# Both ends of a DLRM tower on one core: the last tile's pairs moved by TensorE, another order of turns, and turns of the identity ahead of the first look-ups

**Profile.** One profiled execution on the slowest core, in us unless ns is written; L12 is line 12 of the kernel. 1 busy time (PEld: TensorE's weight loads), 2 busy tenths in 40 slices (PEclk: granted clock), 3 DMA queues, 4 the chain that ended last, 5 costly groups with the idle time before them and its releaser, 6 DMA issues.

```text
span 417.0 us, 14831 instructions
## 1 busy us (share of the span) xinstructions
PE 359.8 (86%) x6278; PEld 341.4 (82%) x6278; DVE 230.0 (55%) x698; ACT 156.0 (37%) x415; POOL 279.7 (67%) x290
## 2 busy tenths in 40 slices
PE   0777755997999899999998999899998999898687
PEld 0676654897999899979997998799987988787676
DVE  6557278683767478637763784557664853110010
ACT  2322434342534344344433542445234434262222
POOL 6777776777777777777777777777777777712000
PEclk9998968999999999999999999999999999899655
DMA  7964584355535354436453545354544433312000
GB/s 175 223 171 129 143 241 112 87 134 131 113 86 134 107 117 99 127 91 138 98 133 84 139 89 143 89 130 103 130 102 115 112 85 95 98 33 55 7 0 0
DMA packets 36013, 45.88 MB, mean 110 GB/s; under 512 B 17910, under 2 KB 28093, under 8 KB 35948
## 3 DMA queue, kind: packets, MB, share of 16 engines
q1 hardware_dynamic: 26907, 26.44, 22.8%
q0 software_dynamic: 9040, 18.50, 21.7%
HBM read 38.09 MB, written 6.82 MB: 108 GB/s over the span
## 4 chain that ended last, share of the span: by engine, by line
PE 75%; DMA 8%; issue 6%; DVE 4%; ACT 2%; POOL 2%; SPq 2%; ACTq 0%; POOLq 0%
PE look_ps L533 32%; PE gram_ps L552 15%; PE turn_ps L516 7%; PE shared_ps L559 6%; PE shared_ps L560 6%; PE shared_ps L561 6%; DMA stage<-in_W_top 3%; DMA rows<-in_tbl,idx 2%; DVE masks L785 2%; PE shared_ps L602 2%; POOL rows L498 2%; DMA ids_b<-in_ids_t 1%; DVE table_lo L771 1%; DMA products<-gram 1%; DMA out_y<-whole 1%
## 5 line engine op out<-in xcount | busy, mean ns | idle before, releaser
L498 POOL DMA_INDIRECT rows<-in_tbl,idx x278 | 276.4, 994 | 88.2 <-issue 78.5
L785 DVE TENSOR_SCALAR masks<-ids_b,row_no 125x256 fp32r<-125x256 int32 x610 | 188.3, 376 | 62.7 <-PE look_ps L533 55.5
L533 PE MATMUL look_ps<-masks,table_hi 125*128 125x256 f32 x610 | 169.3, 309 | 23.2 <-DVE table_lo L771 13.2
L533 PE MATMUL look_ps<-masks,table_lo 125*128 125x256 f32 x610 | 159.8, 293 | 1.0 <-issue 1.0
L533 PEld LDWEIGHTS look_ps<-masks,table_hi 125*128 125x128 f32 x610 | 122.6, 201 | 27.8 <-DVE masks L785 11.7
L533 PEld LDWEIGHTS look_ps<-masks,table_lo 125*128 125x128 f32 x610 | 123.2, 202 | 0.0
L552 PE MATMUL gram_ps<-xt 128*26 128x26 f32 x4096 | 67.4, 219 | 17.3 <-issue 14.4
L552 PEld LDWEIGHTS gram_ps<-xt 128*26 128x26 f32 x4096 | 62.5, 148 | 23.4 <-issue 16.4
L664 ACT COPY xt<-turn_ps 128x512 f32<-128x512 f32 (+2 forms) x82 | 42.8, 526 | 26.4 <-PE turn_ps L516 26.3
L516 PE MATMUL turn_ps<-ident,rows 128*128 128x128 f32 x278 | 46.4, 285 | 5.9 <-DMA rows<-in_tbl,idx 4.7
L674 ACT COPY xt<-look_ps 128x128 f32<-128x128 f32 x138 | 30.0, 270 | 49.6 <-PE look_ps L533 45.1
(11 more groups left out here) (54 smaller groups left out, 248.8 us busy)
## 6 DMA issues: line engine op xcount, KB each, us to landing
ids_b<-in_ids_t SPq DMA_DIRECT2D x69, 125.0 KB
products<-gram SPq DMA_DIRECT2D x15, 416.0 KB
rows<-in_tbl,idx POOLq DMA_INDIRECT x278
xt<-in_tbl SPq DMA_DIRECT2D x4, 560.0 KB
stage<-in_tbl SPq DMA_DIRECT2D x3, 448.0 KB
dense_x<-in_dense_t SPq DMA_DIRECT2D x8, 128.0 KB, 3.5
early<-in_tbl SPq DMA_DIRECT2D x2, 448.0 KB
stage<-in_w1z SPq DMA_DIRECT2D x1, 768.0 KB
```

The source lines that it names most:

```text
L498: pool.indirect_dma_start(rows[:, m % RING, k, :], None, tables[f], bass.IndirectOffsetOnAxis(ap=idx[:, t % 4, f:f + 1], axis=0),).then_in ...
L533: last = nc.tensor.matmul(look_ps[:, v % 2, 0:HS], (table_hi, table_lo)[part][:, table_at[f] + e * PART[f] + k, :], masks[:, m % MASKS, k, :],
L785: last = nc.vector.tensor_scalar(masks[:, m % MASKS, k, :], ids_b[:, v % IDS, :], row_no[:, row_kind[LOOKED[f]], at:at + 1], None, ALU.is_ ...
```

**Timings so far.**

| | before |
|---|---|
| median of 3 runs | 417.73 us (415.0 to 417.76) |
| profiled execution | 418.95 us, span 417.0 us |
| PE busy | 359.8 us (86%) |
| POOL busy | 279.7 us (67%) |
| DVE busy | 230.0 us (55%) |
| ACT busy | 156.0 us (37%) |
| DMA packets | 45.88 MB, mean 110 GB/s |

**Reference program.**

```python
e = jnp.stack([tbl_0[ids[:, 0]], ..., tbl_25[ids[:, 25]]], axis=1)   # (2048, 26, 128), float32
combined = jnp.concatenate([e, r_dense_x[:, None, :]], axis=1)
interact = jnp.einsum('bfd,bgd->bfg', combined, combined)
z = interact[:, _TRIU_I, _TRIU_J]                                    # 351 pairs of each sample
h = jnp.concatenate([z, r_dense_x], axis=1)                          # 479 wide
h = jnp.maximum(h @ W_top1 + b_top1, 0.0)                            # 512
h = jnp.maximum(h @ W_top2 + b_top2, 0.0)                            # 256
return h @ W_top3                                                    # (2048, 1)
```

**Patch.** At the end the last half becomes one pass of 256 columns. The pairs of the last tile no longer go through DRAM: `move_pairs` multiplies `gram` in SBUF by shifted identities (`mover`) into PSUM, and `upper_shifted` and `split_shifted` split from there. The dense part of all four blocks of layer 1 and three quarters of layer 2 are issued ahead, and layers 5 and 6 of the half before stand ahead of the last tile's products. At the start, tables 7 and 8 arrive in other buffers, their loads stand ahead of the next loads of ids, turns follow each look-up from the second on, and the empty layer slots of the first half are used otherwise. Ahead of the first six look-ups TensorE turns the identity 48, 20, 16, 16, 12 and 8 times into a PSUM tile that nothing reads.

```diff
+BUSY = [48, 20, 16, 16, 12, 8]
 MASKS = 3
-ROOM_OF = {7: 5, 8: 6}
+ROOM_OF = {7: 0, 8: 1}
+IN_XT = 6
 BEFORE_WEIGHTS = 4
-UPPER_AT = {0: [2], 1: [3], 2: [4], 3: [5]}
-LOWER_AT = {(0, 0): [1], (1, 0): [2], (2, 0): [3], (3, 0): [4], (4, 0): [5], (5, 1): [6, 7, 8]}
+UPPER_AT = {("L", 0): 2, ("L", 1): 3, ("L", 2): 4, ("L", 3): 5, ("T", 3): 6, ("L", 5): 7, ("T", 5): 8}
+LOWER_AT = {(0, 0): 1, (1, 0): 2, (2, 0): 3, (3, 0): 4, (4, 0): 5, (4, 1): 6, (5, 0): 7, (5, 1): 8}
...
     for n in range(FIRST):
         yield "L", n, 0
         yield "L", n, 1
-        if n not in (2, 4):
+        if n > 0:
...
-    between = [[("G", a, r) for r in range(ROUNDS)] + pairs(), layer(0), layer(1), turn(b, 0), layer(2), turn(b, 1),
-               layer(3), turn(b, 2), layer(4) + turn(b, 3), turn(b, 4, 5) + [("S", h, KZ)], [("G", b, 0)], [("G", b, 1)],
-               turn(ahead, 0), layer(5), turn(ahead, 1), turn(ahead, 2), turn(ahead, 3) + layer(6), turn(ahead, 4)]
+    first, second = [("G", a, r) for r in range(ROUNDS)], [("G", b, r) for r in range(ROUNDS)]
+    if h == 0:
+        between = [first, turn(b, 0), turn(b, 1), [], turn(b, 2), [], turn(b, 3), [], turn(b, 4),
+                   turn(b, 5) + [("S", h, KZ)], second[:1], second[1:],
+                   turn(ahead, 0), [], turn(ahead, 1), [], turn(ahead, 2), turn(ahead, 3, 4)]
+    elif h < LAST:
+        between = [first + pairs(), layer(0), layer(1), turn(b, 0), layer(2), turn(b, 1),
+                   layer(3), turn(b, 2), layer(4) + turn(b, 3), turn(b, 4) + [("S", h, KZ)], second[:1], second[1:],
+                   turn(ahead, 0), layer(5), turn(ahead, 1), turn(ahead, 2), turn(ahead, 3) + layer(6), turn(ahead, 4)]
+    else:
+        between = [first + pairs(), layer(0), turn(b, 0), layer(1), layer(2), turn(b, 1), layer(3), turn(b, 2),
+                   layer(4, 5), turn(b, 3), layer(6), [("S", h, KZ)], turn(b, 4), second]
...
 def steps():
     yield from first_steps()
     for h in range(HALVES):
         yield from half_steps(h)
     yield "D", LAST, 0
-    for p in (LAST - 1, LAST):
-        for t in range(KZ):
-            yield "S", p, t
-        for u in range(USES):
-            yield "E", p, u
-def width(p):
-    return HS if p < LAST - 1 else P
+    yield "W", TILES - 1, 0
+    yield "D", LAST, 1
+    for t in range(KZ):
+        yield "S", LAST, t
+    yield "V", LAST, 0
+    for u in range(USES):
+        yield "E", LAST, u
...
-                    ((early, 0), (early, 1), (stage, 0), (stage, 1), (stage, 2), (late, 0), (late, 1), (late, 0), (late, 1))]
+                    ((early, 0), (early, 1), (stage, 0), (stage, 1), (stage, 2), (late, 0), (late, 1), (early, 0), (early, 1))]
...
-        turn_ps = psum("turn_ps", [P, 2, 4 * P])
-        look_ps = psum("look_ps", [P, 2, 2 * HS])
+        side_ps = psum("side_ps", [P, 4, 4 * P])
+        turn_ps, look_ps = side_ps[:, 0:2, :], side_ps[:, 2:4, :]
...
-            if p == LAST and u < L20:
-                return (look_ps, turn_ps)[u // 2][:, u % 2, 0:P]
-            return shared_ps[:, use_no(p, u) % 2, 0:width(p)]
-        def columns(p):
-            return slice(P, HS) if p == LAST else slice(0, width(p))
+            if p == LAST and u in (2, 3):
+                return gram_ps[:, u - 2, 0:HS]
+            return shared_ps[:, use_no(p, u) % 2, 0:HS]
...
-                next_ids(sp, i)
-            for v in range(NL, FIRST + IDS):
+            for v in range(FIRST, FIRST + IDS):
...
+            sp.wait_ge(s_table_lo, NL)
+            sp.sem_inc(s_load_open, 1)
...
-                elif kind == "G" and i == ROUNDS - 1:
-                    assert waiting is None
-                    open_aside(sp, n)
-                    put_aside(sp, n, ASIDE_SP, s_aside)
-                    open_pairs(sp, n)
-                    lay_out_pairs(sp, n, LAST_SP, s_pairs[n % HALF])
...
-            open_aside(pool, TILES - 1)
-            put_aside(pool, TILES - 1, ASIDE_POOL, s_aside_pool)
-            open_pairs(pool, TILES - 1)
-            lay_out_pairs(pool, TILES - 1, LAST_POOL, s_pairs_pool)
...
+            def keep_busy(n):
+                for _ in range(n):
+                    nc.tensor.transpose(shared_ps[:, 0, 0:P], ident[:], ident[:])
...
-            def dense_part(p):
-                pe.wait_ge(s_split, splits(p, 0))
+            def dense_parts(h, us):
+                pe.wait_ge(s_split, splits(h, 0))
+                if us[0] == 0:
+                    pe.wait_ge(s_taken, use_no(h, 0))
+                else:
+                    pe.wait_ge(s_gram_taken, TILES * ROUNDS)
+                for u in us:
+                    at = slice(u * P, (u + 1) * P)
+                    split_products(out_of(h, u), (w1_hi[:, KZ, at], w1_lo[:, KZ, at]),
+                                   (z_hi[:, KZ, :], z_lo[:, KZ, :]), True, False)
+            def move_pairs(t):
+                pe.wait_ge(s_mover, 1)
+                pe.wait_ge(s_gram_taken, (t + 1) * ROUNDS)
                 pe.wait_ge(s_look_taken, len(LOOKS))
                 pe.wait_ge(s_xt, len(ALL_BATCHES))
-                cs = columns(p)
-                for n in range(N1):
-                    at = slice(n * P, (n + 1) * P)
-                    split_products(out_of(p, n), (w1_hi[:, KZ, at], w1_lo[:, KZ, at]),
-                                   (z_hi[:, KZ, cs], z_lo[:, KZ, cs]), True, False)
-            def layer2(p, n, out):
+                for top in BANDS:
+                    z, n = PLACE[top][1], min(KZ, top)
+                    for q in range(Q):
+                        at = q * APART
+                        last = nc.tensor.matmul(side_ps[:, q, (KZ - n) * GROUPS:KZ * GROUPS],
+                                                mover[at:at + top, P - z:2 * P - z],
+                                                gram[at:at + top, t % 2, top - n:top, :].rearrange("p j g -> p (j g)"),
+                                                start=top == BANDS[0], stop=top == BANDS[-1])
+                last.then_inc(s_moved, 1)
+            def layer2(h, n, out):
+                ahead = N1 - 1 if h == LAST else 0
+                if n == 0:
+                    for t in range(ahead):
+                        pe.wait_ge(s_split, splits(h, K1 + t))
+                        for m in range(N2):
+                            add_hidden(h, t, m, out_of(h, L20 + m))
+                for t in range(ahead, N1):
+                    if n == 0:
+                        pe.wait_ge(s_split, splits(h, K1 + t))
+                    last = add_hidden(h, t, n, out)
+                return last
+            def add_hidden(h, t, n, out):
                 at = slice(n * P, (n + 1) * P)
-                for t in range(N1):
-                    if n == 0:
-                        pe.wait_ge(s_split, splits(p, K1 + t))
-                    last = split_products(out, (w2_hi[:, t, at], w2_lo[:, t, at]),
-                                          (h_hi[:, t, 0:width(p)], h_lo[:, t, 0:width(p)]), t == 0, t == N1 - 1)
-                return last
-            def layer3(p, out):
-                pe.wait_ge(s_taken, use_no(p, L30))
+                return split_products(out, (w2_hi[:, t, at], w2_lo[:, t, at]),
...
+                    if n < FIRST and i == 0:
+                        keep_busy(BUSY[n])
                     look_up(n, i)
                 elif kind == "G":
                     tile_products(n, i)
                 elif kind == "D":
-                    dense_part(n)
+                    dense_parts(n, (2 * i, 2 * i + 1))
+                elif kind == "W":
+                    move_pairs(n)
...
-                    act.wait_ge(s_table_lo, 2)
+                    act.wait_ge(s_table_lo, NL)
...
+            def upper_shifted():
+                act.wait_ge(s_moved, 1)
+                nc.scalar.copy(z_hi[:, 0:KZ, P:HS].rearrange("p t (q g) -> p t q g", q=Q),
+                               side_ps[:, :, 0:KZ * GROUPS].rearrange("p q (t g) -> p t q g", t=KZ)).then_inc(s_z_upper, 1)
...
+            nc.vector.memset(mover[:], 0.0).then_inc(s_no_mover, 1)
+            dve.wait_ge(s_no_mover, 1)
+            dve.wait_ge(s_ident, 1)
+            for q in range(Q):
+                rows_q = slice(q * APART, (q + 1) * APART)
+                last = nc.vector.tensor_copy(mover[rows_q, P:P + APART], ident[rows_q, rows_q])
+            last.then_inc(s_mover, 1)
...
+            def split_shifted():
+                dve.wait_ge(s_z_upper, uppers(LAST, KZ - 1) + 1)
+                for t in range(KZ):
+                    lower(by_quad(z_lo[:, t, P:HS]), side_ps[:, :, t * GROUPS:(t + 1) * GROUPS],
+                          by_quad(z_hi[:, t, P:HS])).then_inc(s_split, 1)
```

More of the change, by code:

```diff
@@ L86 @@
 BANDS = list(range(NF, 0, -KZ))
-LAST_SP, LAST_POOL = BANDS[0::3] + BANDS[1::3], BANDS[2::3]
 GET_AFTER, GET_STEP = 4, 3
-ASIDE, ASIDE_SP, ASIDE_POOL = [(0, P)], [(0, P // 2)], [(P // 2, P)]
 L20 = N1
@@ L94 @@
 SPLITS = K1 + N1
-PASSES = HALVES + 1
-LAST = PASSES - 1
+LAST = HALVES - 1
```

(148 more changed lines are left out.)

**Effect.** Change in run time: -4.8%.

| | before | changed |
|---|---|---|
| median | 416.89 us (415.0 to 417.76, 4 runs) | 396.63 us (393.84 to 399.64, 4 runs) |
| ratio | | 0.9521, 95% interval 0.9426 to 0.9616 |
| profiled execution, its span | 418.95 us, 417.0 us | 394.47 us, 392.7 us |
| last gather begins | 365.3 us | 358.7 us |
| first products of tile 3 | 118.7 us | 113.8 us |

Measured again beside other kernels, the changed kernel took 392.78 us (391.43 to 395.19, 6 runs), ratio 0.9482 (0.9435 to 0.9529). Beside this second measurement and the experiment with widened matmuls the kernel before took 414.77 us (11 runs), beside the other experiments 416.23 us (13 runs). The ratios leave out single executions that ran in a slower state (over 1.5% above the fastest of the same kernel), and they are not the quotients of the medians.

The account below looks back on a forecast made before the run. TensorE, nearly full, and GpSimd, gathering almost without a break, were taken to pace the middle together. Last products at 366 us plus 31 for the end gave a 397 us span; 2 more for the execution gave 399 us, range 390 to 410.

Parts of the forecast that it names:

- The end: From the first of the last tile's products to the span's end: 27 us at full clock, 38 at half, taken as 31.
- the moving matmuls: In the end, after the change: 36 matmuls that move the last tile's pairs, estimated at 6 us for full clock.
- the last steps behind the last wide matmul: At the very end: last activations, layer 3 and the store, put at some 6 us.
- the splits: In the end, after the change: put at 2 us.
- layers 1 and 2: In the end: 36 matmuls of 256 columns and 24 more, about 6.5 us at full clock, 13 at half.
- the figure for the full clock: The stretch from the last tile's products to the span's end, products and their copy included: 27 us at full clock.
- DRAM and the stores held TensorE back until 389.95 us: End before the change: the DRAM way and stores delayed TensorE, then two 128-column passes ran at half clock, 27 us.
- the last gather comes at most some 7 us earlier: GpSimd waited only 7.5 us in all for TensorE, which caps what the start can save at the last gather.
- about 6 us of it reach the last products: TensorE comes out 5 to 8 us ahead at the start; GpSimd's cap lets about 6 through to the last products.
- the weights are asked for 8 us earlier: At the start: with tables 7 and 8 loaded ahead of the ids into other buffers, weights requested about 8 us earlier.
- the turns of the identity: At the start: 120 turns, mostly in waits; elsewhere 0.1 to 0.2 us each, 5 us at most past first look-up.
- The last products: The last tile's products, forecast to begin at 366 instead of 372.6 us.

**Why the prediction was right, and where its terms were off.**

The main cause of the measured gain is the end: TensorE near the full clock (0.97 and 0.89 in the last two windows, against 0.50), one wide pass, and pairs that stay off DRAM. In the profiles, the stretch from the first products of the last tile to the span's end fell from 44.4 to 22.4 us; with only the end changed the kernel took 398.2 us against 416.2 (measured ratio 0.962, against 0.952 and 0.948 with the start changed too). The 22 us fall into three parts, by kernels that stand between the two. Each part is the difference of two single profiles, and the old end itself took 44.4 us in one profile and 42.6 in another, so each holds to about 2 us:

- 8.7 us are the clock of TensorE (8.3 of them lie behind the wait for the store). Before, the end was two passes of 128 columns, whose last 27 us ran at a granted clock of 0.50. With the same two passes and every matmul merely widened to 256 columns, the stretch took 35.7 us, and the kernel 406.7 us.
- 5.4 us more come with one pass of 256 columns in place of two (35.7 to 30.3 us, the pairs still through DRAM): half as many matmuls, one chain of activations, no wait of 3.3 us for the store of the last scores. How they divide was not measured apart. The two layers of the half before used to run in this stretch, under the way through DRAM, and now stand ahead of the last products. The way from tile 14's products to the last tile's was 17.1 to 19.7 us in three profiles with the old end and 19.6 to 23.7 in five with the new one. So some us of the 22 are paid ahead of the stretch, and the end alone took 18 us off the median.
- 7.9 us are the moving matmuls in place of the way through DRAM (30.3 to 22.4 us). The way out and back was 11.8 us from the copy to the first user; with 36 moving matmuls the same distance is 4.8 (copy at 375.64, first matmul of layer 1 at 380.43).

Point by point:

- The end, put at 31 us (27 at the full clock, 38 at half) from the first of the last products, was the term that was mis-sized most: 22.4 us. The mechanism was right (no DRAM, one pass, a better clock), but the moving matmuls were put at 6 us, which neither a row nor a run shows, and took 2.8, the last steps behind the last wide matmul at 6 us and took 4.3 (388.4 to 392.7), the splits at 2 us and took 1.2 at most, and the clock was forecast between half and full where matmuls were slow for only 3.4 us: layers 1 and 2 took 8.0 us, forecast at 6.5 to 13. Even the figure for the full clock, 27 us, was 4.6 us too high.
- That before the change DRAM and the stores held TensorE back until 389.95 us, and two narrow passes at half the clock followed for 27 us, was half right. The first pass had done 36 matmuls by 386.4 us at a granted clock of 1.00. What then held it was the store alone, 3.3 us. The long price was the clock, which stood at 0.50 from 389.95 us to the end.
- That the last gather comes at most some 7 us earlier held: 358.7 instead of 365.3 us.
- That about 6 us of it reach the last products stays open. In the two profiles it is 2.3 us (370.3 instead of 372.6), but that moment moves by as much from one execution to the next: 370.3 and 367.0 us in two profiles of the changed kernel, 372.6 and 367.7 in two kernels that are the same up to there. In time, the new start with the old end was worth 0.4% (0 to 0.8%), 3.4 us at most. With the new end it was worth more: from 398.2 us with the old start to 391.0 with the new one without the turns. The forecast took the gathers alone to set the last products. Its sum left out the two layers that the change puts ahead of them; in the mean the distance above is 3 us longer with the new end.
- That the weights are asked for 8 us earlier held (39.7 against 48.1 us), and ScalarE had them 4.1 us earlier.
- That the turns of the identity fall mostly into waits held. They raise the speed of the first look-up from 0.21 to 0.12 us a matmul and fill 17.0 us, while the waits for tables and masks shrink from 23.1 to 5.8 us. The look-ups start at the pace at which the tables are ready all the same, and the last of the first six ends at 41.3 us with the turns and 42.1 without. Without the turns the changed kernel took 391.0 us, with them 392.8 and 396.6 us in two measurements, intervals overlapping. They are no part of the gain.
- The last products were put 4.3 us too early (366 instead of 370.3) and the end 8.6 us too long, and the two errors partly cancelled: 397 us forecast for the span and 392.7 in the profile; 399 forecast and 396.6 measured for the median, 392.8 when measured again. That the median came within 3 us is in part luck.

What the granted clock did here, in figures. In the kernel before it was 1.00 from 380.0 to 386.6 us and, behind the wait of 3.33 us, 0.50 to the end, though TensorE was busy for 8.9 of the 10 us from 390 to 400. Twice as wide matmuls did not take the wait away (it was 3.11 us) nor the drop behind it (0.50 from 385.96 to 389.16 us); what they changed, by 8.7 us of the profile, was that the clock came back (0.98 from 389.2 us to the end). The changed kernel had a drop (0.50 from 379.8 to 382.8 us) with no wait right ahead of it: TensorE was busy for 4.63 of the 4.76 us from 375.64 to 380.40, and its last pause was one of 1.45 us at 372.59. What makes the clock fall, and what keeps it down under narrow matmuls, these runs do not show.

**What to carry to other kernels.**

Where a tail runs at half the clock (here 0.50), look at how wide its matmuls are before counting them: in float32r, 128 columns cost here what 256 do, and two passes of 128 columns, made to start half of the last piece of work earlier, were slower than one of 256 and ran at a granted clock of 0.50 for their last 27 us. A small re-layout through DRAM at the end of a kernel (here 11.8 us) can be a few matmuls with shifted identities (4.8 us). Turns put ahead of the look-ups raised the speed of the first from 0.21 to 0.12 us a matmul and brought nothing here, where TensorE waited for tables and masks (23.1 us without them): look first at what is waited for. And what a change to the start is worth at the end has to be measured with the end that it will have: here between 0 and 0.8% with the old one and some us more with the new one.

**What the runs showed of the hardware.**

- In float32r a matmul of 128 columns issued every 0.11 us at a granted clock of 1.00 (kernel before, 381.2 to 386.4 us) and every 0.21 us at 0.50 (from 390.2 us). One of 256 columns issued every 0.11 to 0.12 us at 1.00 (changed kernel, 383.0 to 388.4 us) and every 0.21 us at 0.50 (379.8 to 382.8 us).
- After a wait of 3.1 to 3.3 us the granted clock fell, under matmuls of 128 columns (the kernel before) and of 256 (the same, widened). Under those of 128 columns it stayed at 0.50 for 27 us to the end, and so it did in the kernel before with the new start, for some 24 us after a wait of 1.75 us. Under the same matmuls at 256 columns 0.50 was granted from 385.96 to 389.16 us and 0.98 from there to the end. Ahead of the wait, 48 matmuls of 128 columns in a row (381.05 to 386.35 us) had run at 1.00.
- The 36 moving matmuls (2 to 26 rows by 64 or 96 columns, float32, 72 instructions in the trace, on four groups of rows in turn) took 2.8 us, under half of the 6 us that were forecast. Why they took so little was not tested.
- The granted clock of the first windows is not to be trusted: the profile without turns shows 1.00 from 10 to 20 us, while the 16 matmuls of its first look-up, from 10.0 to 13.4 us, issue every 0.21 us, as at 0.50 in the end of the kernel before. The spacing of the matmuls is the better witness.
- The same code varies by up to 1.5% between executions (393.84 to 399.64 us). Its profile has pauses marked "issue" inside the products (0.86 us at 351.45, 1.74 at 354.29, 1.45 at 372.59), and in the kernel before matmuls took 0.21 us from 362.6 to 365.4 us, behind such a pause of 1.27 us at 358.34; that these make the difference between executions was not tested.
